# The first FFN operand of tiles 2 to 63 turned by a transposing DMA instead of TensorE

## What was changed

From tile 2 on the eight TensorE transposes and the eviction `evac_u` are gone. ScalarE subtracts MAGIC in place in `uq` (`centre_u`, after GELU of chunk 4), and SyncE issues a transposing DMA from `uq` to `uT`, behind that of `gq` and ahead of the store of the output tile. `u_quant` is placed behind chunk 4 instead of chunk 5 on VectorE, and `abs_z`, which it needs, behind chunk 2 instead of 3 on ScalarE. Tiles 0 and 1 are still turned by TensorE.

```diff
--- before.py
+++ after.py
@@ -184,7 +184,7 @@
         names += ["w1L%d" % i for i in range(8)] + ["w2L0", "w2L1", "boL", "b1L0", "b1L1", "b1L2", "b1L3", "rwE", "rwS", "rcL", "lA", "lX", "lN", "lT", "vxL", "lO", "lE", "lS", "b2L", "yhR", "yhE"] + ["oL%d" % i for i in range(3)]
         names += ["xbL0", "xbL1", "oSt0", "oSt1"]
         names += ["yR", "hR", "fR", "yE", "hE", "fE", "gE", "zE", "dY", "dZ", "dF", "aZ", "sQ", "uR", "gR", "uX", "uE", "gC", "gL",
-                  "oR", "pRy", "pRz", "pRg", "pRf", "vO", "gO", "sO"]
+                  "oR", "pRy", "pRz", "pRg", "pRf", "vO", "uC", "uL", "gO", "sO"]
         SM = {}
         for name in names:
             SM[name] = ctx.enter_context(nc.semaphore(name))
@@ -342,12 +342,19 @@
                     sp.wait_ge(SM["fR"], q - 1)
                 sp.dma_start_transpose(out=gT[q % 2][:], in_=gq[:].bitcast(BF16)).then_inc(SM["gL"], 16)
 
+            def turn_u(y):
+                sp.wait_ge(SM["uC"], y - 1)
+                sp.wait_ge(SM["hR"], 8 * (y - 1))
+                sp.dma_start_transpose(out=uT[y % 2][:], in_=uq[:].bitcast(BF16)).then_inc(SM["uL"], 16)
+
             for it in range(1, nt + 3):
                 a, q = it - 3, it - 1
                 if it + 3 < nt:
                     load_o(it + 3)
                 if 0 <= q < nt:
                     turn_g(q)
+                if it + 1 < nt:
+                    turn_u(it + 1)
                 if 0 <= a < nt:
                     sp.wait_ge(SM["oR"], a + 1)
                     if a < nt - NLATE:
@@ -568,7 +575,10 @@
             def chunk_h(b, ch):
                 n = 8 * b + ch
                 if ch == 0:
-                    t.wait_ge(SM["uE"], b + 1)
+                    if b >= 2:
+                        t.wait_ge(SM["uL"], 16 * (b - 1))
+                    else:
+                        t.wait_ge(SM["uE"], b + 1)
                     if b == 0:
                         t.wait_ge(SM["qkE"], 16 * nst)
                         t.wait_ge(SM["vE"], 8 * nst)
@@ -660,8 +670,6 @@
                     if ch == 4 and it in LATE_AV:
                         t.wait_ge(SM["yE"], y + 1)
                         attend_late(LATE_AV[it])
-                if y < nt:
-                    turn_u(y)
 
         def scalar_prog(s):
             own = Own(s, SM["sO"])
@@ -767,9 +775,11 @@
 
             def evac_u(y):
                 s.wait_ge(SM["uX"], y + 1)
-                if y >= 2:
-                    s.wait_ge(SM["hR"], 8 * (y - 1))
                 s.activation(uT[y % 2][:], pU if y == 0 else pG[:], ACT.Identity, bias=mmag[:, 0:1]).then_inc(SM["uE"], 1)
+
+            def centre_u(y):
+                s.wait_ge(SM["uR"], y + 1)
+                s.activation(uq[:].bitcast(BF16), uq[:], ACT.Identity, bias=mmag[:, 0:1]).then_inc(SM["uC"], 1)
 
             def abs_z(y):
                 s.wait_ge(SM["dZ"], y + 1)
@@ -835,12 +845,12 @@
                         gelu(b, c)
                     if q < nt and c < 4:
                         centre_g(q, c)
-                    if c == 3 and y < nt:
+                    if c == 2 and y < nt:
                         abs_z(y)
+                    if c == 4 and y < nt:
+                        centre_u(y)
                     if c == 5 and it in LATE_AV:
                         evac_late(LATE_AV[it])
-                if y < nt:
-                    evac_u(y)
                 if b < nt:
                     square(b)
                 if it in LATE_MAX:
@@ -1038,7 +1048,9 @@
                 own.done(v.tensor_scalar(ccb[:], ccb[:], MAGIC, None, ALU.add))
                 own.wait()
                 if y >= 1:
-                    v.wait_ge(SM["uX"], y)
+                    v.wait_ge(SM["uX"], min(y, 2))
+                if y >= 3:
+                    v.wait_ge(SM["uL"], 16 * (y - 2))
                 v.tensor_scalar(uq[:], zb[y % 5][:], cca[:, 0:1], ccb[:, 0:1],
                                 ALU.mult, ALU.add).then_inc(SM["uR"], 1)
 
@@ -1147,7 +1159,7 @@
                     if 0 <= b < nt:
                         h_evac(b, c)
                         g_max(b, c - 1)
-                    if c == 5 and y < nt:
+                    if c == 4 and y < nt:
                         u_quant(y)
                     if c == 4 and it in LATE_NORM:
                         late_norm(LATE_NORM[it])
```

## The computation

```python
# x: [8, 8192, 1024] float32, one batch per core; 16 heads of 64; F = 4096
x = x + _layernorm(attn(_layernorm(x), Wqkv, bqkv, Wo, bo))     # softmax over the heads of one token
x = x + _layernorm(ffn(_layernorm(x), w1, b1, w2, b2))

def act_quant(x):
    scale = 127.0 / clip(max(abs(x), axis=-1), 1e-5)
    return clip(round(x * scale), -128, 127) / scale
def weight_quant(w):
    scale = 1.0 / clip(mean(abs(w)), 1e-5)
    return clip(round(w * scale), -1, 1) / scale
def bitlinear(x, w, b):
    return einsum('bsd,fd->bsf', act_quant(rmsnorm(x)), weight_quant(w)) + b
def ffn(x, w1, b1, w2, b2):
    return bitlinear(gelu(bitlinear(x, w1, b1), approximate=False), w2, b2)
```

## The kernel as it stood

| what | value |
|---|---|
| median of 3 runs | 3100.25 us (2945.04 to 3288.82) |
| the profiled execution's own time | 2943.57 us |
| its span, slowest core (all: 2928.2 to 2942.0) | 2942.0 us |
| busy over the span: PE, DVE, ACT | 96%, 81%, 57% |
| PE busy in 2000 to 2400 us | 399.31 of 400.00 us, granted clock 1.00 |
| DVE, ACT busy in 2000 to 2400 us | 336.62, 186.89 us |
| DMA share in 2000 to 2400 us | 0.33 |
| `centre_g`, ACT, 128x1024 bf16 from f16 | mean 1133 ns |
| `evac_u`, ACT, 128x1024 bf16 from f16 | mean 1114 ns |

### Its profile

The page is one execution under the profiler, slowest core; times in us unless marked ns, Lnnn a source line. Parts: engine busy times, 40 slices in busy tenths (PEclk is TensorE's granted clock), DMA queues, the critical chain, the costliest instruction groups (busy, mean ns, idle before and its releaser), DMA issues.

```text
span 2942.0 us, 53754 instructions; the slowest of 8 cores (2928.2 to 2942.0 us)
## 1 busy us (share of the span) xinstructions
PE 2813.3 (96%) x18247; PEld 1323.8 (45%) x18434; DVE 2370.1 (81%) x4028; ACT 1676.0 (57%) x1966; POOL 413.8 (14%) x1096
## 2 busy tenths in 40 slices
PE   4899999999978999999999999999999999999997
PEld 1444444444433444444444444444444444444443
DVE  2588888888747888888889888888888888888884
ACT  2788889989965455554554544444444444444442
POOL 3111111111001111111111111111111111111110
PEclk9999999999988999999999999999999999999998
DMA  8998867777746333333333332332332332332322
GB/s 157 199 242 229 233 167 211 201 188 206 190 136 167 73 82 72 87 82 76 83 85 74 80 80 71 76 80 72 75 81 72 76 80 71 76 80 71 76 69 58
DMA packets 547871, 337.07 MB, mean 115 GB/s; under 512 B 476560, under 2 KB 490896, under 8 KB 544656
## 3 DMA queue, kind: packets, MB, share of 16 engines
q1 hardware_dynamic: 496352, 217.69, 30.9%
q10 hardware_dynamic: 31744, 75.51, 8.9%
q0 software_dynamic: 19504, 40.42, 6.3%
HBM read 198.25 MB, written 76.55 MB: 93 GB/s over the span
## 4 chain that ended last, share of the span: by engine, by line
PE 87%; ACT 5%; DMA 3%; issue 3%; DVE 1%; ACTq 0%; POOL 0%; SPq 0%; DVEq 0%; POOLq 0%
PE pH L581 30%; PE pF L655 30%; PE pj L470 11%; PE pY L636 7%; PE pj L481 6%; DMA xs<-x 1%; PE pS L497 1%; PE pO L509 1%; PE pG L565 1%; DMA wst<-w1T 1%; PE pX L449 1%; ACT kT L683 1%; ACT kT L682 1%; ACT qT L683 1%; ACT qT L682 1%
## 5 line engine op out<-in xcount | busy, mean ns | idle before, releaser
L581 PE MATMUL pH<-w,uT 128*128 128x512 fp8e4 x4096 | 969.6, 380 | 4.7 <-DVE hb L1052 3.2
L655 PE MATMUL pF<-w,gT 128*128 128x512 fp8e4 x4096 | 968.6, 380 | 4.3 <-DMA gT<-gq 2.3
L781 ACT ACTIVATE hb<-hb 128x512 f32<-128x512 f32 x512 | 320.6, 626 | 981.0 <-DVE hb L1052 980.2
L655 PEld LDWEIGHTS pF<-w,gT 128*128 128x128 bf16 x4096 | 401.5, 98 | 490.5 <-issue 9.7
L581 PEld LDWEIGHTS pH<-w,uT 128*128 128x128 bf16 x4096 | 401.1, 98 | 490.5 <-issue 11.5
L470 PE MATMUL pj<-tT,wq 128*128 128x512 bf16 x1928 | 466.9, 384 | 26.3 <-issue 14.1
L1052 DVE SCALAR_TENSOR_TENSOR hb<-pH,two,b1b 128x512 f32<-128x512 f32 x512 | 380.8, 744 | 116.1 <-PE pH L581 109.0
L1057 DVE TENSOR_REDUCE gm<-hb 128x1 f32<-128x512 f32 x512 | 346.9, 678 | 17.8 <-ACT hb L781 16.8
L829 ACT ACTIVATE gq<-gq,mmag 128x1024 bf16<-128x1024 f16 x256 | 289.7, 1133 | 4.9 <-DVE gq L1073 4.9
L470 PEld LDWEIGHTS pj<-tT,wq 128*128 128x128 bf16 x2048 | 188.9, 99 | 229.7 <-issue 31.2
L481 PE MATMUL pj<-wq,tT 128*128 128x512 bf16 x1021 | 235.7, 381 | 11.3 <-ACT qT L683 7.4
(11 more groups left out here) (120 smaller groups left out, 2899.4 us busy)
## 6 DMA issues: line engine op xcount, KB each, us to landing
wst<-w1T ACTq DMA_DIRECT2D x64, 512.0 KB, 6.9
wst<-w2T ACTq DMA_DIRECT2D x64, 512.0 KB, 6.4
xs<-x POOLq DMA_DIRECT2D x120, 256.0 KB, 7.0
xb<-x SPq DMA_DIRECT2D x60, 512.0 KB
out<-fb SPq DMA_DIRECT2D x60, 512.0 KB
vscr<-vn SPq DMA_DIRECT2D x128, 128.0 KB, 6.5
vh<-vscr SPq DMA_DIRECT2D x120, 128.0 KB, 7.2
oscr<-oT SPq DMA_DIRECT2D x15, 1024.0 KB, 9.1
```

Of the source, the lines that this page charges most:

```text
L581: ins = t.matmul(pH[:, n % 3, :], uT[b % 2][:, et, :], w1[:, ch, et, :], start=(et == 0), stop=(et == 7))
L655: ins = t.matmul(pF[:, 512 * half:512 * half + 512], gT[c % 2][:, kt, :], w2[:, kt, 512 * half:512 * half + 512], start=(kt == 0), stop=(k ...
L781: s.activation(hb[:, 512 * c:512 * c + 512], hb[:, 512 * c:512 * c + 512], ACT.Gelu).then_inc(SM["gE"], 1)
```

## Expected

TensorE was taken to bound the loop, busy 399.31 of 400 us, so the saved transposes count in full and the added work costs nothing: 2943.6 - 27 = 2916 us, 2902 to 2945 in 8 of 10 cases.

## Timing with the edit

The edit hardly moved the run time (-0.36%).

The changed kernel takes 2933.10 us (median of 7 runs, 2930.03 to 2934.44), the kernel before 2946.21 us in the same set. The ratio is 0.9964 with a 95% interval of 0.9951 to 0.9977, so the change makes the kernel faster by 0.4%, about 11 us, where 27 us were forecast. Three of the kernel before's seven runs were disturbed (3100.25 to 3350.31 us, two of them among the three runs of the first table), and the ratio is taken from its other four, 2941.57 to 2946.21 us.

What follows compares the result with a forecast made beforehand.

Steps and rivals of the forecast that it cites:

- The price of the transposes: TensorE in the loop: the transposes cost 0.44 us per tile, not their row's 0.61; over 62 tiles 27 us, 0.9%.
- The landing: The new DMA from SyncE lands near 2042.6, or 2046.1 if it takes 6.7 us; the first chunk wants it at 2046.2.
- The strongest counter-case: Transposing DMAs hinder each other; small one lands about 9 us after issue, first chunks start 1.7 us later: 105, 3049 us.
- VectorE only in another order, and the chunk evictions that TensorE needs keep a chunk of slack: In the loop, VectorE's same work in a new order does not delay the evictions TensorE needs; nothing added to the sum.
- the later store and load have an iteration to land: On SyncE behind the new DMA, the store and load issued later still land in time; nothing added to the sum.

## Review

### Why the prediction was only half right

**The main cause of the outcome.** The change does save 0.445 us of TensorE per iteration, 27 us over the run, but four iterations, those of tiles 8, 13, 18 and 23, gave 18 to 20 us of it back. In each of these ScalarE copies an attention tile, left over from the first phase, out of the PSUM tile `pY` that the output projection then overwrites. The change put VectorE's rounding ahead of the eviction of chunk 5, and ScalarE's subtraction (`centre_u`) ahead of GELU of chunk 5. These copies, which stand behind that GELU, came 4.9 us later, and the projection waited 11.2 us in all on core 1 and then ran at a lower clock. With only those copies moved one chunk earlier, ahead of `centre_u`, the 60 iterations from tile 2 to tile 62 took 1874.3 to 1876.6 us instead of 1887.5 to 1890.1 (1894.3 before the change), and the ratio to the kernel before went from 0.9964 to 0.9922.

**The price of the transposes was right.** The prediction took 0.44 us from the distance of starts and not 0.61 from the row of the transposes. Ordinary iterations went from 31.53 to 31.08 us. The Trainium skill, page "TensorE: Matmul & The Clock Gate", Part 1, "Wait — 56ns, not 53.3ns?", gives a warm start-to-start of 55.6 ns for 128 columns and 215.7 ns for 512. The trace agrees: 0.445 us for eight transposes and 3.45 us for sixteen matmuls of 512.

**The landing was right, but for the first one.** It was read as 3.2 us after the issue and measured as 3.1, and no ordinary iteration of the changed kernel waits for it. The first operand that comes by the DMA, tile 2's, does come late, and TensorE waits 4.0 to 4.2 us for it. The kernel before waited 4.1 us for the rounding at the same place, so this costs under 1 us. The strongest counter-case, two transposing DMAs that hinder each other by several microseconds, did not happen: the large one, of `gq`, lands in 7.0 us after 6.7 before.

**The step that failed: "VectorE only in another order, and the chunk evictions that TensorE needs keep a chunk of slack".** The prediction put the new order of VectorE and ScalarE at nothing. That holds in the ordinary iterations. But it took one ordinary iteration as the pattern of all. It never costed the four with a left-over attention tile, although the code places a 4.7 us copy behind GELU of chunk 5, and TensorE's projection waits for that copy. Before, 2.7 us lay between the end of the copy and the projection, so a delay of 4.9 us could not fit. Of the 2.65 us that one such projection idled, 0.84 comes from the two placements alone (the rounding one chunk earlier on VectorE, and the absolute values that it needs one chunk earlier on ScalarE), as a kernel with only these and TensorE's transposes showed. Another 0.44 is the time that the transposes used to fill. The remaining 1.4 is that GELU of chunk 5 starts later still, behind `centre_u` and behind a VectorE that reaches the eviction of that chunk later. That last split is read from timelines and not from a run of its own.

**The idle time cost a clock as well.** Behind the 2.65 us wait the 16 matmuls of the projection took 5.14 us instead of 3.45, with a granted clock of 0.66 over that stretch against 1.00 before it, a mix of the levels 2.4 and 1.2 GHz. Behind the 0.84 us wait of the kernel with only the placements they took 3.45 us. So 11.2 us of waiting became about 19 us: 11.2, and 3 x 1.69 + 2.8 for the slower matmuls. The length of the wait alone does not decide this: near the start of the loop the same trace has a wait of 2.74 us with a granted clock of 1.00 throughout, and what sets the two apart was not tested.

**A second step was wrong but did little harm here: "the later store and load have an iteration to land".** The load of `xb`, the residual input of a coming tile, does not have an iteration. Before the change it was issued 7.3 us before the next tile's first chunk and used 11.1 us after it, 18.4 us in all, and where VectorE waited for it in the timelines it came 15.4 and 15.7 us after its issue, behind a store of the same size. The change took 3 us of that slack, since SyncE issues the load behind the wait for the rounded operand. VectorE's sum, which had not waited for it before, now did, for 3.9 us in all in 1600 to 2800 us on core 1 and 8.8 and 9.1 us on cores 0 and 4. With the DMA kept and the rounding put back behind chunk 5 the slack was gone and the kernel took 2982.77 us, 1.4% more than before the change. The same kernel with the load at the head of the iteration took 2913.27 us, ratio 0.990. So the rounding one chunk earlier was needed, but only because the load stood in the wrong place. The Trainium skill, page "DMA: Bandwidth & Descriptors", "Queues, rings and completion order", says that all DMAs of one issuing engine share a row of rings whose descriptors are consumed in ring order. The trace agrees in that the attention tile, issued behind store and load, lands in a median of 15.4 us, and in 11.3 with the load moved away.

**The size of the whole.** By the traces' medians over the eight cores, the stretch from the first chunk of tile 1 to that of tile 62 went from 1922.6 to 1914.8 us, the tail behind it stayed at 105.7, and the entry, which scatters by over 10 us between cores, moved by 1.1. That is about 9 of the 11 us of the ratio. The rest is within that scatter of the slowest core and is not explained further.

### What to carry to other kernels

Work taken off the bounding engine counts only if the order of the others is checked in every kind of iteration and not in the ordinary one alone: list the irregular ones, and for each the waits with the least slack. In a queue that runs in order, an instruction that waits for a late result delays everything behind it (SyncE's load here, 2982.77 against 2913.27 us), so independent loads belong ahead of such a wait. The simplest form of this change that was run is the DMA alone, with the rounding where it was and the load moved ahead, at 0.990 instead of 0.996.

### What was unexpected about the hardware

An idle time of 0.84 us ahead of sixteen matmuls left them at 3.45 us. One of 2.65 us made the same sixteen take 5.14 us, so that the wait cost 1.6 times its length. Yet one of 2.74 us in the same trace, near 917 us, left the 16 matmuls behind it at full pace:

```profile
916.96 3.61 PE L591 MATMUL pH<-w,uT 128*128 128x512 fp8e4 x16 [2.74 <-DVE hb L1064]
...
910.00:920.00 10.00, 7.26 (x35) 3.13 (x34) 8.66 (x16) 4.23 (x6) 1.53 (x4) 1.00 0.34 110
```

A transposing DMA of 128x1024 elements of two bytes lands 3.1 us after its issue and one of 128x4096 in 7.0 us, so four times the data takes 2.3 times as long.
